# Dealing six, four and two weight-product units instead of four, six and two to the gaps of a period

### Which function is being tuned?

```python
x = x + xattn(layernorm(x), ctx)                  # (2, 1024, 256), ctx (2, 77, 256)
h = layernorm(x)
y1 = ln(h + mha(h), g1, be1)                      # attention over the 2 rows of the batch axis
gates = softmax(y1 @ wg); idx = argmax(gates)     # top-1 of 8 experts, capacity 256
hmid = einsum("ecd,edf->ecf", disp, w1) + b1      # no activation between the two layers
y = einsum("ecf,efd->ecd", hmid, w2) + b2
moe = where(keep, gate * y, 0)
x = x + ln(y1 + moe, g2, be2)
```

### What was edited?

The sum of every period stays, and so does the unit at which gap 1 ends; two units move from gap 1 to gap 0 in periods 1 to 7.

```diff
-UNITS = [(0, 0, 0), (4, 6, 2), (4, 6, 2), (4, 4, 4), (4, 6, 2), (4, 6, 2), (4, 6, 2), (4, 4, 4), (4, 8, 4), (8, 4, 16)]
+UNITS = [(0, 0, 0), (6, 4, 2), (6, 4, 2), (6, 2, 4), (6, 4, 2), (6, 4, 2), (6, 4, 2), (6, 2, 4), (4, 8, 4), (8, 4, 16)]
```

### Where does the old version spend its time?

The page is one execution under the profiler, slowest core; times in us unless marked ns, Lnnn a source line. Parts: engine busy times, 40 slices in busy tenths (PEclk is TensorE's granted clock), DMA queues, the critical chain, the costliest instruction groups (busy, mean ns, idle before and its releaser), DMA issues.

```text
span 210.6 us, 3301 instructions
## 1 busy us (share of the span) xinstructions
PE 191.2 (91%) x1026; PEld 145.4 (69%) x1026; DVE 151.8 (72%) x504; ACT 67.6 (32%) x179; POOL 111.0 (53%) x153
## 2 busy tenths in 40 slices
PE   6999999999999999999999999889999979999500
PEld 2768788687777877867786786676787767778300
DVE  0547265988798798899979879979748204699970
ACT  2123212341523241442143245123231162566440
POOL 2345135313757565578277547557462750467673
PEclk9999999999999999999999999999999999999975
DMA  6999999983714824002292185290375189712211
GB/s 187 284 366 429 293 378 418 395 301 92 311 40 107 325 84 150 3 0 100 50 353 100 50 277 195 103 364 37 124 227 228 49 256 360 284 37 92 81 36 52
DMA packets 12153, 40.10 MB, mean 190 GB/s; under 512 B 1901, under 2 KB 5249, under 8 KB 10824
## 3 DMA queue, kind: packets, MB, share of 16 engines
q1 hardware_dynamic: 9520, 34.41, 46.0%
q0 software_dynamic: 2096, 5.05, 6.6%
q10 hardware_dynamic: 520, 0.44, 0.7%
HBM read 28.62 MB, written 12.62 MB: 196 GB/s over the span
## 4 chain that ended last, share of the span: by engine, by line
issue 27%; POOL 24%; PE 23%; DVE 12%; DMA 8%; ACT 2%; POOLq 1%; SPq 0%; DVEq 0%
DMA slot_rows<-disp,slot 5%; PE psW L936 4%; POOL zw L295 4%; POOL hb L269 3%; PE psTB L850 3%; POOL x_sb L299 3%; POOL slot_rows L314 3%; POOL disp L263 3%; POOL rstd_b L259 2%; POOL rstd_y L259 2%; DMA wx_sb<-in_wx 2%; PE psKV L906 2%; DMA arena<-slot_rows 2%; POOL nmb L290 1%; DVE stats_z L774 1%
## 5 line engine op out<-in xcount | busy, mean ns | idle before, releaser
L936 PE MATMUL psW<-ring 128*128 128x256 f32 x256 | 60.3, 381 | 0.0
L936 PEld LDWEIGHTS psW<-ring 128*128 128x128 f32 x256 | 47.6, 190 | 6.7 <-issue 0.9
L314 POOL DMA_INDIRECT slot_rows<-disp,slot x16 | 16.2, 1015 | 12.7 <-issue 5.1
L384 POOL DMA_INDIRECT out_x<-disp,arena x16 | 16.5, 1029 | 6.9 <-issue 5.7
L263 POOL TENSOR_TENSOR disp<-xres,rows 128x512 f32<-128x512 f32 x8 | 10.3, 1286 | 16.6 <-DVE o_sb L597 16.6
L850 PE MATMUL psTB<-arena,wc 128*128 128x256 f32 x64 | 15.6, 386 | 1.2 <-DVE xres L559 1.2
L913 PE MATMUL psP<-wo_sb,oT 128*128 128x264 f32 x64 | 16.0, 393 | 0.0
L906 PE MATMUL psKV<-win_sb,hd 128*128 128x512 f32 x32 | 15.1, 593 | 0.0
L913 PEld LDWEIGHTS psP<-wo_sb,oT 128*128 128x128 f32 x64 | 11.7, 190 | 3.2 <-issue 1.3
L850 PEld LDWEIGHTS psTB<-arena,wc 128*128 128x128 f32 x64 | 11.6, 190 | 3.2 <-issue 1.9
L404 ACT ACTIVATE x1T<-psTB 128x512 f32<-128x512 f32 x8 | 4.8, 597 | 27.2 <-PE psTB L850 27.2
(11 more groups left out here) (172 smaller groups left out, 421.7 us busy)
## 6 DMA issues: line engine op xcount, KB each, us to landing
ring<-in_w12in SPq DMA_DIRECT2D x8, 2048.0 KB, 9.0
slot_rows<-disp SPq DMA_DIRECT2D x8, 514.0 KB, 7.5
arena<-slot_rows SPq DMA_DIRECT2D x7, 514.0 KB, 7.6
out_x<-x_sb SPq DMA_DIRECT2D x8, 256.0 KB, 4.0
arena<-in_x_fm SPq DMA_DIRECT2D x1, 1024.0 KB, 9.3
x_sb<-in_x_tok SPq DMA_DIRECT2D x1, 1024.0 KB, 11.4
win_sb<-in_win SPq DMA_DIRECT2D x1, 640.0 KB, 7.1
rows<-in_rows SPq DMA_DIRECT2D x1, 640.0 KB, 8.3
```

Source lines behind the costliest of these rows:

```text
L314: pool.indirect_dma_start(out=xdisp, out_offset=bass.IndirectOffsetOnAxis(ap=slot[:, l, j:j + 1], axis=0), in_=disp[:, l * NJ + j, :], in_ ...
L384: pool.indirect_dma_start(out=out_rows, out_offset=bass.IndirectOffsetOnAxis(ap=slots_i[:, e, s, TOK:TOK + 1], axis=0), in_=zo[:, c:c + D] ...
L936: mm = pe.matmul(AC[:, c * D:(c + 1) * D], ring[:, e % 2, 0, t, c * P:(c + 1) * P], ring[:, e % 2, 1, t, :], start=(t == 0), stop=(t == 7))
```

### What were the times without the change?

| | before |
|---|---|
| time, median of 3 runs | 211.97 us (211.38 to 212.06) |
| time of the profiled execution, its span | 212.31 us, 210.6 us |
| busy: TensorE, VectorE, ScalarE, GpSimd | 91%, 72%, 32%, 53% |
| TensorE's matmuls of the units (L936) | 60.3 us, 256 instructions |
| TensorE idle from 40 to 185 us: until `xres` of VectorE, before `x1_rep` (L850) | 1.2 us in 4 places (0.20, 0.37, 0.50, 0.17) |
| the same: until `o_sb` of VectorE, before `o_transposes` (L875) | 0.7 us in 1 place |

### What happened to the run time?

The kernel now needs 2.7% more time.

The changed kernel took 217.68 us (median of 6 runs, 216.28 to 219.34) against 212.01 us for the kernel before (median of 6, 211.38 to 212.54): 5.67 us more by the medians, a ratio of 1.0268 with a 95% interval of 1.0215 to 1.0321. It is slower. The profiled execution took 218.38 us with a span of 216.6 us, against 212.31 and 210.6 before.

What follows compares the result with a forecast made beforehand. TensorE was taken as nearly always busy in periods 1 to 7, with what releases it deciding. 0.89 + 0.84 + 0.55 + 0.52 - 0.50 + 0.6 = 2.9 us, nearly all reaching the end, gave 214.7 us, range 213.0 to 216.0.

Steps and rivals of the forecast that it cites:

- the chain of waits that was named: From x1_rep through ScalarE's x1T, then th, to o_sb and o_transposes: 4.48 us, which gap 1 covered exactly.
- the bias sums cover the chain: Periods 2, 5 and 6: bias sums of about 1.0 us cover the span from x1_rep to o_sb.
- period 7 stays as it is: Period 7 has no x1_rep, so its time was to stay unchanged.
- TensorE then waits for `o_sb`: Later x1_rep and shorter gap 1: +0.89 us in period 1, +0.52 in period 4, +0.55 in period 3.
- the moved units fill the waits for VectorE's `xres`: Ahead of x1_rep, moved unit matmuls fill TensorE's xres waits, 1.2 us in all, 0.37 in period 4.
- ScalarE's copy of a finished expert: Periods 2 and 6, gap 0: next unit waits for the copy, about 0.84 us with the way back.
- its own terms, 0.84 less 0.17: Period 6: the copy's wait less the 0.17 us xres wait filled, put at about +0.6 us.
- nearly all of the sum reaches the end: The rest of the kernel hangs on periods 1 to 7, so nearly all of 2.9 us reaches the end.
- the other side: VectorE does not pass on the later th; filled xres waits remain as gain: 210.8 us; chance of faster 0.06.

### Why was the prediction too small?

The kernel was forecast to become slower, at 214.7 us with 213.0 to 216.0 as range; it took 217.68. The direction and the chain of waits that was named were right. Two steps failed, and with them the size: that the bias sums cover the chain in periods 2, 5 and 6 (1.35 us of waiting), and that period 7 stays as it is (0.86 us, half of it carried over from the first). In all, 2.9 us were summed up, and 4.89 us were lost between the first unit and the end of the profiled executions, beside a later first load of expert weights that is not the change's.

The main cause of the measured outcome: the change puts two units, 0.89 us of TensorE's work, ahead of TensorE's step `x1_rep`, and ScalarE works through its list in order. In each period it has `x1_relu` (which writes `x1T` and needs `x1_rep`) ahead of `tanh` (which writes `th`, from which VectorE makes `o_sb`). A later `x1_rep` makes `o_sb` late, and TensorE then waits for `o_sb`, or for what VectorE does behind it. With the two swapped on ScalarE, and the units dealt as the change deals them, the kernel took 213.39 us instead of 217.68; the same swap in the kernel before gave 211.88 instead of 212.37 (before, timed beside it). Of this, the Trainium skill says in "PSUM — Partial Sum Buffer", section "Engine vs sequencer instructions", that the queues of ScalarE, VectorE and GpSimd are strict first-in, first-out. The trace agrees: with its input there at 86.32, `th` ran at 86.82, behind an `x1T` that started at 86.33.

Period by period, as time between the starts of two `o_transposes`, the TensorE step that reads `o_sb`, in the two traces (period 1: from the first unit), after less before. `b12p` is the tile into which VectorE adds up the bias sums:

| period | forecast us | measured us | |
|---|---|---|---|
| 1 | +0.89 | +0.86 | 7.09 instead of 6.23 |
| 2 | +0.84 | +0.99 | 18.42 instead of 17.43 |
| 3 | +0.55 | +0.99 | 17.98 instead of 16.99; 0.48 of it is the wait for `b12p` of period 2 |
| 4 | +0.52 | +0.34 | 18.07 instead of 17.73 |
| 5 | -0.50 | -0.65 | 17.87 instead of 18.52 |
| 6 | +0.6 | +1.24 | 19.06 instead of 17.82; 0.44 is the wait for `b12p` of period 5 |
| 7 | 0 | +0.86 | 16.55 instead of 15.69; 0.43 is the wait for `b12p` of period 6, 0.33 a longer wait for `o_sb` |
| sum | 2.9 | 4.63 | |

- That the moved units fill the waits for VectorE's `xres` ahead of `x1_rep`: right. All 1.2 us of them are gone.
- That TensorE then waits for `o_sb`, because the span from `x1_rep` to `o_transposes` is fixed at 4.48 us and gap 1, the units dealt behind `x1_rep`, no longer fills it: right, and near in size in periods 1 and 4 (0.78 and 0.79 us of waiting).
- That ScalarE's copy of a finished expert, now inside gap 0 (the units dealt ahead of `x1_rep`), holds the next unit: right in periods 2 and 6, and near in size: TensorE idled 0.78 us each, which is 0.94 from start to start, where 0.84 was forecast. The 0.2 us that the forecast put between the last matmul and the copy were 0.04 (46.32 to 46.36). For period 6 its own terms, 0.84 less 0.17, give 0.67; 0.6 was put down.
- That in periods 2, 5 and 6 the bias sums, small products of TensorE between gap 1 and `o_transposes`, cover the chain: this step failed. They cover it for `o_transposes` alone. The sums have to be added up by VectorE, which does so only after `o_sb` and the routing behind it, and TensorE's `out_projection` waits for that addition before it overwrites the tile. The step asked only for the first consumer of the late `o_sb` and not for what stands behind it on VectorE. It left out 0.48 + 0.44 + 0.43 = 1.35 us of idle time. All three waits are gone in the kernel of 213.39 us, with `tanh` ahead of `x1_relu` on ScalarE.
- That period 7, which has no `x1_rep`, stays as it is: this failed too, by 0.86 us. Half of it is the `b12p` wait of period 6, carried over. Most of the rest comes from VectorE's step `hd`, which took 1.11 us instead of 0.77, as told below; in this period TensorE already waited for `o_sb` (0.70 us before, 1.03 after), so what delays VectorE reaches TensorE in full.
- That nearly all of the sum reaches the end: right. 4.63 us at the last `o_transposes` of the table became 4.89 at the end.
- That a filled wait might remain as a gain (210.8 us), the other side: that took VectorE not to pass on the later `th`, and it passed it on. Only with `tanh` ahead of `x1_relu`, and no expert ending in a gap 0, did a kernel with units moved come out under the kernel before: 211.50 us against 212.37. The swap of `tanh` and `x1_relu` without any units moved gave 211.88, so that gain is not laid to the units.

Why the medians lie 5.67 us apart and not 4.89 is open in part. In the profiled execution 1.11 us came with the later first load. The same deal with `router_places` put back ahead of the two moved units had no wait for that load in its trace, and took 217.21 us, 4.84 more than the kernel before timed beside it. Whether the changed kernel's other runs waited for the load is not known; they have no trace.

### What carries over to other kernels?

Before filler work is moved ahead of a step, follow that step's result to the engine that reads it and look at what stands behind it in that engine's list: a short operation that is ready, but queued behind the moved step's consumer, is delayed as well. A wait that other work seems to cover must be followed through every consumer on the late engine, not just the first. And where one PSUM tile, which TensorE writes, is refilled group by group, let the group end where other work of TensorE stands anyway: here the copy cost about 0.9 us inside a gap and nothing at its end.

### What did the runs show of the hardware?

VectorE's `hd` (one 128x256 subtraction from SBUF to SBUF, the on-chip memory) took between 0.42 and 1.45 us in the kernel before. Timeline of the kernel before in the step from period 6 to 7, GpSimd and VectorE:

```profile
124.63 1.27 POOL L269 TENSOR_TENSOR hb<-h_sb,bo 128x512 f32<-128x512 f32 x1
125.41 0.77 DVE L575 TENSOR_TENSOR hd<-hT 128x256 f32<-128x256 f32 x1 [0.36 <-ACT hT L396]
```

The same of the changed kernel:

```profile
130.36 1.27 POOL L269 TENSOR_TENSOR hb<-h_sb,bo 128x512 f32<-128x512 f32 x1
130.80 1.11 DVE L575 TENSOR_TENSOR hd<-hT 128x256 f32<-128x256 f32 x1 [0.36 <-ACT hT L396]
```

Each time `hd` ends 0.28 us after GpSimd's `hb` ends: 126.18 against 125.90, and 131.91 against 131.63. In period 4 of the kernel before, where `hb` starts at 88.97 and `hd` at 89.07, it is 90.52 against 90.24, and `hd` takes 1.45 us. VectorE had nothing to do with `hb`'s data there; it seems to get on only when GpSimd is through. The change made the two start closer together, 0.44 instead of 0.78 us apart, and `hd` is 0.34 us longer. No experiment moved `hb` alone, so this is read from the times and not shown by a run. The Trainium skill's page "SBUF — State Buffer", section "Who interferes with whom", says that a VectorE instruction with two SBUF inputs contends with a GpSimd instruction that reads SBUF. Its section "SBUF: two separate sides" says that whichever of such two starts first gets the shared port pair for the whole instruction. By that rule `hd` would end shortly after `hb`, and the trace agrees.

The same pattern stands in the chain from `o_sb` to `b12p`. `over`, one of VectorE's five routing steps between them, works on 128x2 values. It took 1.01 to 1.03 us in periods 2 to 7 of both kernels, where a GpSimd sum that `o_sb` releases (L263) starts just ahead of it, and 0.17 us in periods 8 and 9, where no such sum runs. Timeline of the changed kernel in period 2, GpSimd and VectorE, and in period 8, VectorE:

```profile
52.63 1.26 POOL L263 TENSOR_TENSOR disp<-xres,rows 128x512 f32<-128x512 f32 x1 [4.49 <-DVE o_sb L597]
...
52.90 1.02 DVE L659 TENSOR_SCALAR over<-loc 128x2 f32<-128x2 f32 x1
...
157.20 0.17 DVE L659 TENSOR_SCALAR over<-loc 128x2 f32<-128x2 f32 x1
```

In all twelve cases `over` ends 0.01 to 0.03 us after GpSimd's sum (here 53.92 against 53.89). The 0.85 us between the two lengths are more than each of the three waits for `b12p` (0.48, 0.44 and 0.43 us), so by these rows the estimate is that none of the three would have arisen with GpSimd's sum at another place. No run moved it, so this too is read from the times.
